# Causal attention with a quantized gate: V moved out of the first stage, chunks in ascending order

### Which function is being tuned?

```python
B, S, D, H, Dh = 4, 4096, 1024, 16, 64
xn = (x - mean(x)) / sqrt(var(x) + 1e-5)            # over the last axis
qkv = xn @ qkv_weights                               # D x 3D
q, v = heads of qkv, (B*H, S, Dh)
k = transpose(pre_k, (0, 2, 3, 1)).reshape(-1, S, Dh)  # K's reshape mixes tokens and head elements
a = softmax(causal(q @ k^T / sqrt(Dh)))
s = a @ v, heads side by side
xs = max(max|xn|, 1e-6) / 127 of each row;  xq = clip(round(xn / xs), -128, 127)
g = silu(xq @ weight_q^T * xs * weight_scale + bias)   # weight_q is 1024 x 1024 int8
out = x + s * g
```

### What was edited?

- In the first stage only x, its statistics, the transposes and K remain. K is made in four accumulations of a tile, for two halves of the tokens (m) and the two heads of a pair (h), by 32 matmuls of 64 stationary and 256 moving columns instead of 8 of 128 and 512; the permutation matmul, its copy and one of the two scatters go. Six buffers of x instead of four, three of the normalized x instead of two.
- The normalization is done by ScalarE for even tiles and by GpSimd for odd ones. ScalarE takes the transposed x out of PSUM, which VectorE did. VectorE takes V out of PSUM, which ScalarE did.
- The loads of Wv, Wq, the FFN weights and the constants are issued before tiles 5, 11, 17 and 21 of the first stage.
- V's matmuls are fillers of the second stage, beside Q and the FFN. The chunks are in ascending order. V and Q of a chunk come as late as the units allow; an FFN tile comes once its chunk is complete, those of the last chunk before.
- The attention sums are stored in f32 where the transposed x of the same chunk lay. Gate and residual are applied there, a tile of 128 tokens by 512 columns at a time, and stored from there; only the last chunk is done by pairs of heads.

The diff, cut to its core:

```diff
-        CH = list(range(NC - 1, -1, -1))
-        self.units = [(c, P, jb) for c in CH for P in range(NPAIR) for jb in range(4 * c + 4)]
-        self.group = {(c, P): n for n, (c, P) in enumerate((c, P) for c in CH for P in range(NPAIR))}
+        self.units = [(c, P, jb) for c in range(NC) for P in range(NPAIR) for jb in range(4 * c + 4)]
+        self.group = {(c, P): n for n, (c, P) in enumerate((c, P) for c in range(NC) for P in range(NPAIR))}
+        self.ends = {}
+        for u, (c, P, jb) in enumerate(self.units):
+            self.ends[c, P] = u
...
-            if i == 4:
-                add(("wq",))
             if i + 1 < NT:
                 add(("tr", i + 1))
-            add(("kv", i))
-            if i + 2 < NT:
-                add(("norm", i + 2))
-            add(("vev", i))
-            if i + 4 < NT:
-                add(("load", i + 4))
+            add(("kk", i))
+            if i + 3 < NT:
+                add(("norm", i + 3))
+            if i + NX < NT:
+                add(("load", i + NX))
             if i >= 1:
                 add(("scat", i - 1))
-            if i + 3 < NT:
-                add(("stats", i + 3))
-            if i in early:
-                add(early[i])
-            if i == NT - 2:
-                for k in range(8):
-                    add(("q", self.NC - 1, 0, k))
+            if i + 4 < NT:
+                add(("stats", i + 4))
+            for at, kind in ((4, "wv"), (10, "wq"), (16, "w8"), (20, "cst")):
+                if i == at:
+                    add((kind,))
...
+        due_groups = []
+        for c in range(NC):
+            for f in range(NPAIR):
+                by = at[c, f, 0] - 2
+                if f:
+                    by = min(by, at[c, 0, 4 * c + 3])
+                due_groups.append((by, ("q", c, f), self.ends[c - 1, f] if c else -1))
+            for j in range(4):
+                due_groups.append((at[c, 0, 4 * c + j], ("v", 4 * c + j), -1))
+        due_groups.sort(key=lambda g: g[0])
+        ffn = list(range(NT))
+        have = set()
+        open_group = []
+        later = []
+        gated = set()
+        now = {"u": -1}
+        closed = set()
...
+                if e[1] + 2 < NT:
+                    seq.append(("pl", e[1] + 2))
+            if e[0] == "f":
+                i, k = e[1:]
+                if k in (0, 2, 5) and i + 1 < NT:
+                    seq.append(({0: "pn", 2: "pm", 5: "pq"}[k], i + 1))
+                if k == 1 and i // 4 < NC - 1:
+                    seq.append(("res", i))
...
+        def demand(group):
+            while group not in have:
+                if open_group:
+                    step()
+                else:
+                    begin(due_groups.pop(0)[1])
+
+        def may_ffn(u):
+            return bool(ffn) and (ffn[0] // 4 == NC - 1 or (ffn[0] // 4, NPAIR - 1) in closed)
+
         def av(u):
             c, P, jb = units[u]
+            if P == 0:
+                demand(("v", jb))
             seq.append(("av", u))
             if jb == 4 * c + 3:
                 n = self.group[c, P]
-                seq.append(("norm_o", n))
-                while any(4 * c + j not in gated for j in range(4)):
-                    if later:
-                        due(later[0][0])
-                    else:
-                        step()
-                seq.append(("out", n))
-
+                seq.append(("no", n))
...
+            demand(("q", c, P))
+            while due_groups and due_groups[0][0] <= u:
+                demand(due_groups[0][1])
             seq.append(("sc", u))
             pend.append(u)
-            due(u)
+            later_upto(u)
             if not (units[pend[0]][2] == 0 and len(pend) <= LAG + HOLD):
                 for _ in range(2):
                     if len(pend) > LAG:
                         av(pend.pop(0))
-            credit += room[u] * pace(u)
-            while now["n"] < len(steps) and credit >= steps[now["n"]]["w"]:
-                credit -= steps[now["n"]]["w"]
+            urgent = need(u)
+            left = sum(weight(e) for e in open_group) + 8.0 * len(due_groups) + 10.0 * len(ffn)
+            mean = left / max(sum(room[u:]) - 4, 1.0)
+            credit += room[u] * max(urgent, mean)
+            while credit >= 1.0:
+                if not open_group:
+                    may_q = bool(due_groups) and due_groups[0][2] < u
+                    if may_ffn(u) and (urgent < 0.999 * mean or not may_q):
+                        begin_ffn()
+                    elif may_q:
+                        begin(due_groups.pop(0)[1])
+                    else:
+                        credit = min(credit, 2.0)
+                        break
+                if credit < weight(open_group[0]):
+                    break
+                credit -= weight(open_group[0])
                 step()
...
-    qlast = sb("qlast", [128, NPAIR, TC], BF16)
+    qT = sb("qT", [128, NPAIR, TC], BF16)
+
+
+    first = ExitStack()
+    Wk = sb("Wk", [128, 8, DL], BF16, first)
+
+    Wkv = Wk[:].rearrange("p k (q h d) -> p k q h d", q=NPAIR, h=2)
+    xst = [sb(f"xst{i}", [128, D], F32, first) for i in range(NX)]
+    xnb = [sb(f"xnb{i}", [128, D], BF16, first) for i in range(3)]
...
+    gB = sb("gB", [128, 4, DL], BF16)
     z1 = sb("z1", [128, DL], F32)
     th = sb("th", [128, DL], F32)
-    on = sb("on", [128, 4, 128], F32)
-    xres = [sb(f"xres{i}", [128, 4, 128], F32) for i in range(2)]
-    outs = [sb(f"outs{i}", [128, 4, 128], F32) for i in range(2)]
+    xres = [sb(f"xres{i}", [128, 512], F32) for i in range(2)]
+
+    att = [xnT[:, c, :, :].rearrange("p k n -> p (k n)").bitcast(F32).rearrange(
+        "p (t n) -> p t n", t=4) for c in range(NC)]
...
+            elif e[0] == "norm" and e[1] % 2 == 1:
+                i = e[1]
+                if i >= 3:
+                    g.wait_ge(s_tr, i - 2)
+                g.wait_ge(s_nmr, i + 1)
+                g.tensor_scalar(xnb[i % 3][:], xst[i % NX][:], rstd[:, i:i + 1], nmr[:, i:i + 1],
+                                ALU.mult, ALU.add).then_inc(s_xn[1], 1)
...
                 kd = kT[:, :, :].rearrange("p q (d m) -> p q d m", m=G)
-                v4 = sT[i % 2][:].rearrange("p (sl he) -> p sl he", sl=2) \
-                                 .rearrange("p sl (h e) -> p sl h e", h=8)
-                lo = v4[0:64, :, 0::2, :].transpose([0, 2, 3, 1])
-                hi = v4[64:128, :, 1::2, :].transpose([0, 2, 3, 1])[:, :, :, ::-1]
-                v.wait_ge(s_sw, i + 1)
-                v.wait_ge(s_kt, i + 1)
-                v.tensor_copy(kd[0:64, :, :, 2 * i:2 * i + 2], lo)
-                v.tensor_copy(kd[64:128, :, :, 2 * i:2 * i + 2], hi).then_inc(s_sca, 1)
+                v.wait_ge(s_k, i + 1)
+                v.tensor_copy(kd[:, :, :, 2 * i:2 * i + 2], kbank(i).rearrange(
+                    "p (m q d) -> p q d m", m=2, q=NPAIR)).then_inc(s_sca, 1)
...
+            elif e[0] == "v" and e[2] == 7:
+                i, b = e[1], plan.bank(*e[:2])
+                v.wait_ge(s_bank, b + 1)
+                v.tensor_copy(v_aug[:, i, :, 0:64], pm[b % 2][:].rearrange(
+                    "p (h e) -> p h e", h=8)).then_inc(s_free, 1)
...
+            elif e[0] == "gt":
+                i = e[1]
+                c, j = i // 4, i % 4
+                v.wait_ge(s_th, i + 1)
+                v.scalar_tensor_tensor(th[:], th[:], 1.0, z1[:], ALU.add, ALU.mult).then_inc(s_gt1, 1)
+                v.wait_ge(s_gt1, i + 1)
+                v.wait_ge(s_O, NPAIR * c + NPAIR)
+                v.tensor_tensor(att[c][:, j, :], att[c][:, j, :], th[:], ALU.mult).then_inc(s_gate, 1)
...
+            elif e[0] == "kk":
                 i = e[1]
                 c, j = i // 4, i % 4
-                sA, sB = sT[i % 2][:, 0:512], sT[i % 2][:, 512:1024]
-                vp = O[:, 512 * (i % 2):512 * (i % 2) + 512]
                 if i == 0:
                     t.wait_ge(s_wk, 16)
-                if i >= 2:
-                    t.wait_ge(s_sca, i - 1)
+                if i >= 4:
+                    t.wait_ge(s_sca, i - 3)
                 t.wait_ge(s_xT, i + 1)
-                for k in range(8):
-                    ins = t.matmul(sA, xnT[:, c, k, 128 * j:128 * j + 128], Wk[:, k, :],
-                                   start=(k == 0), stop=(k == 7))
+                for m in (0, 1):
+                    for k in range(8):
+                        for h in (0, 1):
+                            ins = t.matmul(
+                                kbank(i)[64 * h:64 * h + 64, 256 * m:256 * m + 256],
+                                xnT[:, c, k, 128 * j + 64 * m:128 * j + 64 * m + 64],
+                                Wkv[:, k, :, h, :], start=(k == 0), stop=(k == 7))
                 ins.then_inc(s_k, 1)
-                if i == 0:
-                    t.wait_ge(s_wv, 16)
-                if i >= 2:
-                    t.wait_ge(s_vev, i - 1)
-                for k in range(8):
```

(206 more changed lines are left out.)

289 lines of the change are left out of this document (80 added, 209 removed).

### Where does the old version spend its time?

One profiled execution on the slowest core, in us unless ns is written; L12 is line 12 of the kernel. 1 busy time (PEld: TensorE's weight loads), 2 busy tenths in 40 slices (PEclk: granted clock), 3 DMA queues, 4 the chain that ended last, 5 costly groups with the idle time before them and its releaser, 6 DMA issues.

```text
span 737.6 us, 19945 instructions; the slowest of 8 cores (734.1 to 737.6 us)
## 1 busy us (share of the span) xinstructions
PE 656.2 (89%) x6944; PEld 322.6 (44%) x6944; DVE 352.5 (48%) x641; ACT 595.3 (81%) x705; POOL 211.6 (29%) x329
## 2 busy tenths in 40 slices
PE   1399999999999989999999999999998999999873
PEld 0144444444444445444444444444444444444442
DVE  3078887886653433434443434443333434444332
ACT  1054555445899999999999989999988999999882
POOL 2032222231231313322311222222222233334454
PEclk9999999999999999999999989999999999999995
DMA  8939433511211302103102110222222122142223
GB/s 167 173 95 236 130 117 116 178 51 44 73 30 59 86 4 86 52 9 88 59 2 87 58 29 31 88 59 60 59 60 56 47 72 59 31 116 59 59 72 101
DMA packets 47839, 56.39 MB, mean 76 GB/s; under 512 B 2432, under 2 KB 39296, under 8 KB 47744
## 3 DMA queue, kind: packets, MB, share of 16 engines
q1 hardware_dynamic: 43008, 50.34, 23.3%
q0 software_dynamic: 4160, 4.19, 3.8%
q10 hardware_dynamic: 576, 0.59, 0.4%
HBM read 49.35 MB, written 8.39 MB: 78 GB/s over the span
## 4 chain that ended last, share of the span: by engine, by line
PE 46%; ACT 34%; issue 10%; DMA 4%; DVE 2%; POOL 2%; ACTq 1%; POOLq 0%; DVEq 0%
ACT eT L535 32%; PE sT L628 11%; PE O L646 11%; PE O L579 7%; PE sT L571 7%; DMA Wv<-wv 4%; PE pm L601 3%; PE pm L613 2%; PE pm L557 2%; ACT th L528 1%; PE pm L590 1%; PE sT L583 1%; POOL z L389 1%; ACTq L534 1%; POOL eT L395 1%
## 5 line engine op out<-in xcount | busy, mean ns | idle before, releaser
L535 ACT ACTIVATE eT<-sT 128x1024 bf16<-128x1024 f32 (+1 forms) x576 | 507.0, 970 | 32.2 <-PE sT L628 24.3
L646 PE MATMUL O<-v_aug,eT 128*128 128x65 bf16 x4224 | 220.9, 196 | 13.8 <-POOL eT L395 11.9
L646 PEld LDWEIGHTS O<-v_aug,eT 128*128 128x128 bf16 x4224 | 158.7, 98 | 122.5 <-issue 117.5
L628 PE MATMUL sT<-xnT,kT 64*128 64x512 bf16 (+3 forms) x896 | 169.4, 371 | 23.0 <-ACT eT L535 18.7
L628 PEld LDWEIGHTS sT<-xnT,kT 64*128 64x128 bf16 x896 | 49.5, 93 | 123.9 <-issue 117.9
L395 POOL TENSOR_SCALAR_AFFINE_SELECT eT<-eT 128x256 bf16<-128x256 bf16 x128 | 54.0, 438 | 160.9 <-ACT eT L535 159.4
L613 PE MATMUL pm<-w8s,xqT 128*128 128x512 bf16 x256 | 92.4, 381 | 1.3 <-DVE xqT L460 1.2
L601 PE MATMUL pm<-xnT,Wq 128*128 128x512 bf16 x256 | 92.8, 389 | 0.0
L519 ACT ACTIVATE ktmp<-sT 128x512 bf16<-128x512 f32 x32 | 19.1, 597 | 83.9 <-PE sT L571 83.9
L474 DVE SCALAR_TENSOR_TENSOR z<-pm,xsc,wscB 128x512 f32<-128x512 f32 x32 | 24.0, 750 | 108.7 <-PE pm L613 108.4
L571 PE MATMUL sT<-Wk,xnT 128*128 128x512 bf16 x256 | 62.2, 387 | 13.8 <-DMA Wk<-wk 13.8
(11 more groups left out here) (43 smaller groups left out, 487.9 us busy)
## 6 DMA issues: line engine op xcount, KB each, us to landing
xst<-x SPq DMA_DIRECT2D x32, 512.0 KB, 4.1
x<-x SPq DMA_DIRECT2D x32, 512.0 KB, 4.3
xres<-xr SPq DMA_DIRECT2D x32, 256.0 KB, 4.3
out<-outs SPq DMA_DIRECT2D x32, 256.0 KB, 2.6
Wk<-wk POOLq DMA_DIRECT2D x1, 1024.0 KB, 26.9
Wv<-wv POOLq DMA_DIRECT2D x1, 1024.0 KB, 30.8
Wq<-wq POOLq DMA_DIRECT2D x1, 1024.0 KB, 15.3
w8s<-w POOLq DMA_DIRECT2D x1, 1024.0 KB, 18.5
```

The lines of the kernel that those rows point to most:

```text
L535: a.activation(eT[u % NE][:].rearrange("p (b n) -> p b n", b=2)[:, :, o:512], sT[u % 2][:].rearrange("p (b n) -> p b n", b=2)[:, :, o:512] ...
L628: ins = t.matmul(sT[u % 2][:, 512 * h + o:512 * h + 512], kT[64 * h:64 * h + 64, P, 128 * jb:128 * jb + 128], qT[c][64 * h:64 * h + 64, P, ...
L646: ins = t.matmul(O[:, 512 * h + 65 * it:512 * h + 65 * it + 65], eT[u % NE][:, 512 * h + 128 * it:512 * h + 128 * it + 128], v_aug[:, jb, ...
```

### What were the times without the change?

| what | us |
|---|---|
| time, median of 3 runs (lowest, highest) | 739.8 (739.6, 740.6) |
| profiled execution, its own time | 739.16 |
| its span on the slowest core (other cores from) | 737.6 (734.1) |
| TensorE matmuls busy | 656.2 (89%) |
| ScalarE busy | 595.3 (81%) |
| of it exponentials, 576 | 507.0 |
| VectorE busy | 352.5 (48%) |
| GpSimd busy | 211.6 (29%) |
| mean granted TensorE clock of that core | 0.976 |

### What happened to the run time?

Run time went up by 13.7%.

| | before | after |
|---|---|---|
| time, median of 4 runs, us | 739.85 (739.6 to 740.6) | 841.5 (838.7 to 844.6) |
| ratio to before, 95% interval | 1 | 1.137 (1.133 to 1.142) |
| profiled execution, its own time | 739.16 | 838.73 |
| span of the core shown | 737.6 | 837.1 |
| first exponential starts at | 176.3 | 122.5 |

The change made the kernel 14% slower. Some executions, whatever the kernel, show one die at a lower granted clock and take longer; every ratio here is of executions without that. The first exponential comes 54 us earlier, and what follows takes 153 us more.

A forecast was written before the change was run, and what follows sets the result against it. Two stages add up: the first, paced by TensorE before, ends at 107 us; the second, turning from balanced to TensorE-bound, takes 592 us. Sum 699 us, predicted as 700 us, between 676 and 742, against 739.8 before.

The forecast's parts named there:

- the second stage's sum: Second stage: units, fillers and transposes about 565 us of TensorE against some 526 us on ScalarE; 562 us become about 592.
- the small losses of today: Second stage: losses the kernel already had, unsized, included in going from 562 us to about 592 us.
- The first stage: Before the exponentials: a tile falls from 4.35 to 2.6 us, so the stage ends at about 107 us, 69 us earlier.
- The strongest way to the other side: First stage: K's halves don't overlap, a tile takes 4.1 us, stage ends at 155 us, time 747 us; slower overall 0.11.
- V's price: Second stage: receives V's 256 matmuls of about 0.22 us, 55 us, in a stage going from 562 to about 592 us.
- The order of the chunks: Second stage: ascending order moves short units from end to beginning; about 12 us go and most of that comes back.

### Why was the prediction wrong?

The forecast was 700 us, between 676 and 742, and the kernel took 841.5 us (before: 739.85). The main cause of the slowdown is a stretch of 108 us near the end of the second stage, in which 11 of the 32 tiles of the quantized FFN run one behind the other with no attention unit between them. ScalarE computes no exponential in it. With the gating of the last chunk deferred, so that these tiles are fillers between units like the others, the kernel took 763.7 us, 77.8 us less: three quarters of the 101.7 us that the change lost.

**The step that failed** is the last one of the second stage's sum: "with the small losses of today, 562 us become about 592 us". From the first exponential to the end it took 714.6 us. The sum counts the fillers as time on TensorE (about 565 us with units and transposes, a figure given without its terms) and has no term for where the plan puts them. The kernel shows both halves of the trap. A loop, kept for the last chunk, waits for four gates and puts all FFN work that is left into the sequence if they are not there. And the pace, which had a date for each FFN tile before the change, is now computed to the last unit. In the stretch a tile costs up to 10.95 us, a chain over GpSimd, VectorE and ScalarE that is tied by the order of work on GpSimd and VectorE. Its eight FFN matmuls take 1.9 us at full clock, and in most of the stretch they are not on that chain at all.

**The first stage** was right in mechanism. The forecast had the two 64-column halves of K side by side in the array, and they are: 32 half-width matmuls take 1.94 us, and a tile 2.57 us (forecast 2.6). The Trainium skill, TensorEngine Tiling (Array Packing), Theoretical Speedup, gives a speedup of up to 2x where a dimension is at most 64. The trace agrees, with 1.94 us where eight full-width matmuls of the same work take 1.89 us. The last K copy came at 111.5 us; the forecast had the stage end at 107. The strongest way to the other side that was named, that the halves would not overlap and the time be 747 us, was not what happened.

**The start of the second stage** was missed. The copy of the first Q stood behind the quantization of the first FFN tile in VectorE's order, and the first score came 10 us after the last K copy had started. With the quantization put later as well, the kernel took 754.0 us, 9.6 us less.

**Runs of FFN tiles** were missed too. Where FFN tiles come one for about 8 units, ScalarE was busy 32 of 40 us, and 39 of 40 us in the next stretch, which had next to none. That their chain over GpSimd, VectorE and TensorE slows the units is argued from these shares. With the tiles spaced one for 16 units, the kernel took 743.0 us, 11.1 us less. All of that came in the last chunk, which had 8 of these tiles instead of 11 (142 us against 155 us to the end); up to there both kernels took the same time from the first exponential, within 1 us.

**V's price** was forecast at 30 us net (562 to 592 us) for 55 us of TensorE work. Taking V back into the first stage shortened what follows the first exponential by 34 us with FFN tiles evenly spaced, close to the forecast, and by 54 us with FFN tiles in runs, where their places moved too. In the evenly spaced pair, the 31 us of V's matmuls that lie in the first four chunks cost 28 us, and the 24 us in the last four cost 6 us. On the whole time, V back in the first stage made 16 us more and 4 us less. So the move of V, which is the largest part of what shortened the first stage, is worth between 4 us lost and 16 us gained. The 16 us hold a second change, Q completed earlier, whose cost was not measured by itself.

**The order of the chunks** was priced at about nought, and there the forecast was short again. Even with V out of the second stage, it took 583 to 591 us from the first exponential on, against 561 before. The end is indeed denser: ScalarE was busy 50 of the last 57 us, against 22 of the last 38. What of these 22 to 30 us is the ascending order, what the FFN bound to complete chunks, and what the gate in place was not separated.

With the gating deferred, the first quantization later and the FFN tiles spaced, the kernel took 743.0 us, 3.6 us more than before: in its trace 119 us to the first exponential (forecast 107) and 625 us from there (forecast 592). So the forecast of 700 us would have been missed without the stretch too, by 43 us, and its upper bound of 742 by 1 us. The largest part of that, 22 to 30 us, is the open one of the paragraph above.

### What carries over to other kernels?

A filler costs no more than its TensorE time only while independent work stands between its steps in every engine's order. A plan that demands something by a date has to pace towards that date; print what a "do it all now" loop emits before counting its matmuls. Moving work from a stage limited by TensorE into one that is nearly full on two engines can move its cost with it: here V's matmuls cost 28 of their 31 us where the units are few and short, and 6 of their 24 us where they are many.

### What did the runs show of the hardware?

TensorE's granted clock fell where the FFN stretch made it wait, mostly 2.3 to 4.5 us, between short bursts: 0.66 on average from 636 to 745 us, and eight 512-column matmuls took 3.57 us instead of 1.89. Behind the 6.9 us wait at the start of the second stage, eight took 3.05 us. The Trainium skill, TensorE: Matmul & The Clock Gate, What's actually happening, has 1.2 GHz for an idle and 2.4 GHz for a busy TensorE, and activity as what lifts the lower clock. The 3.57 us agree with the lower level and the 1.89 us with the upper. A latency chain thus also slows its own matmuls, by about 1.7 us a tile. Here that cost little of the stretch, an estimated 3 us: only in the last two of the eleven tiles did something wait for these matmuls, 2.72 + 0.65 and 3.38 us on the chain that ended last, against 1.73 us for eight at the upper level.

Matmuls with 64 stationary columns in the two column halves of the array ran in pairs even though both read all 128 partitions of different moving data: 1.94 us for 32 of 256 columns, 121 ns a pair. One behind the other they would move twice the columns of eight 512-column matmuls, which take 1.89 us, so they would take about 3.8 us by estimate.
